# Gate logits from the two fp32r halves of h^T, with split gate weights, in the projection's bank and later in the step

**Trace summary.** The page is one execution under the profiler, slowest core; times in us unless marked ns, Lnnn a source line. Parts: engine busy times, 40 slices in busy tenths (PEclk is TensorE's granted clock), DMA queues, the critical chain, the costliest instruction groups (busy, mean ns, idle before and its releaser), DMA issues.

```text
span 383.4 us, 7460 instructions
## 1 busy us (share of the span) xinstructions
PE 364.8 (95%) x2086; PEld 305.7 (80%) x2086; DVE 298.7 (78%) x1088; ACT 213.8 (56%) x598; POOL 226.5 (59%) x284
## 2 busy tenths in 40 slices
PE   6698499999999999999999999999999999999996
PEld 5477378888888888888888888888888888888884
DVE  1568799899776898887786877986776898776676
ACT  3667366466555655665466656655656566534340
POOL 1265454855665557747655656929646677556684
PEclk9989699999999999999999999999999999999999
DMA  7866433333423324333323332332423332200000
GB/s 180 254 205 175 146 106 105 117 99 91 139 79 107 109 83 131 99 123 108 105 80 96 102 118 89 111 119 65 131 77 115 88 96 71 64 26 27 26 28 27
DMA packets 29016, 39.48 MB, mean 103 GB/s; under 512 B 2832, under 2 KB 24848, under 8 KB 28976
## 3 DMA queue, kind: packets, MB, share of 16 engines
q1 hardware_dynamic: 28688, 38.74, 34.0%
q10 hardware_dynamic: 288, 0.28, 0.3%
HBM read 31.67 MB, written 3.67 MB: 92 GB/s over the span
## 4 chain that ended last, share of the span: by engine, by line
PE 84%; DVE 7%; DMA 4%; issue 2%; POOL 1%; ACT 1%; SPq 0%; DVEq 0%; ACTq 0%; POOLq 0%
PE bank_m L357 39%; PE bank_h L462 10%; PE bank_q L357 10%; PE bank_s L397 9%; PE bank_q L433 6%; PE bank_t L470 3%; DMA x_in<-in_x 2%; PE bank_t L406 2%; PE bank_t L440 2%; PE bank_er L449 1%; DMA xt<-x 1%; DVE xt L591 1%; DVE hc_junk L713 1%; PE bank_er L411 1%; DVE wp L662 1%
## 5 line engine op out<-in xcount | busy, mean ns | idle before, releaser
L489 ACT ACTIVATE o_act<-bank_m,w 128x256 f32<-128x256 f32 x162 | 67.9, 470 | 58.3 <-PE bank_m L357 58.0
L357 PE MATMUL bank_m<-wexp_hi,hT_hi 128*128 128x512 f32 x224 | 91.3, 408 | 0.0
L357 PE MATMUL bank_m<-wexp_lo,hT_hi 128*128 128x512 f32 x224 | 88.5, 395 | 0.0
L357 PE MATMUL bank_m<-wexp_hi,hT_lo 128*128 128x512 f32 x224 | 88.5, 395 | 0.0
L770 POOL TENSOR_TENSOR f_lo<-f,f_hi 128x224 fp32r<-128x224 f32 x32 | 21.6, 674 | 56.5 <-ACT f_hi L559 56.4
L462 PE MATMUL bank_h<-aT,c_in 125*128 125x112 f32 x384 | 50.6, 284 | 0.0
L357 PEld LDWEIGHTS bank_m<-wexp_lo,hT_hi 128*128 128x128 f32 x224 | 42.1, 188 | 10.2
L397 PE MATMUL bank_s<-cT,qT 128*112 128x375 f32 x128 | 47.4, 494 | 1.2 <-ACT qT L540 1.2
L357 PEld LDWEIGHTS bank_m<-wexp_hi,hT_hi 128*128 128x128 f32 x224 | 42.2, 188 | 7.5
L357 PEld LDWEIGHTS bank_m<-wexp_hi,hT_lo 128*128 128x128 f32 x224 | 42.3, 189 | 7.3
L462 PEld LDWEIGHTS bank_h<-aT,c_in 125*128 125x128 f32 x384 | 47.9, 201 | 0.0
(11 more groups left out here) (94 smaller groups left out, 840.2 us busy)
## 6 DMA issues: line engine op xcount, KB each, us to landing
cT<-in_ctx_t SPq DMA_DIRECT2D x32, 375.0 KB, 4.4
c_in<-in_ctx SPq DMA_DIRECT2D x32, 375.0 KB
x_in<-in_x SPq DMA_DIRECT2D x32, 112.0 KB, 2.3
out_x<-xt SPq DMA_DIRECT2D x28, 128.0 KB, 3.2
wexp<-in_We SPq DMA_DIRECT2D x8, 256.0 KB, 4.4
wqv<-in_W_qv SPq DMA_DIRECT2D x1, 1024.0 KB, 12.4
xt<-x SPq DMA_DIRECT2D x8, 112.0 KB, 2.2
xt<-x SPq DMA_DIRECT2D x8, 96.0 KB, 2.1
```

The source lines that it names most:

```text
L357: mm = pe.matmul(dst, lhs[a], rhs[b], start=first and n == 0, stop=last and n == 2)
L489: ins = act.activation(o_act[t % 2][:, 2 * (u - 1) + j, :], bank_m[n % 3][:, j * D:(j + 1) * D], ACT.Copy, scale=w8[:, t, 2 * u + j:2 * u ...
```

**Starting point.**

- time, median of 3: 384.94 us (384.01 to 384.95)
- the profiled execution: 385.18 us, its span 383.4 us
- PE (TensorE) busy: 364.8 us, 95%
- DVE (VectorE) busy: 298.7 us, 78%
- ACT (ScalarE) busy: 213.8 us, 56%
- POOL (GpSimd) busy: 226.5 us, 59%
- granted TensorE clock, mean: 0.986
- chain that ended last: PE 84%, DVE 7%, DMA 4%

**Task.**

```python
def _L0_ffn_ref(x, Wg, We):
    logits = jnp.einsum('btd,de->bte', x, Wg)          # Wg: 256 x 8
    gate = jax.nn.softmax(logits, axis=-1)
    top_val, top_idx = jax.lax.top_k(gate, K)          # K = 2
    top_w = top_val / (jnp.sum(top_val, axis=-1, keepdims=True) + 1e-09)
    x_experts = jnp.einsum('btd,edm->btem', x, We)     # We: 8 x 256 x 256
    x_sel = jnp.take_along_axis(x_experts, top_idx[..., None], axis=2)
    return jnp.sum(x_sel * top_w[..., None], axis=2)
x = x + jnp.tanh(g_xattn[0]) * _L0_xattn_ref(_layernorm(x, axis=-1), ctx_1024, ...)
x = x + jnp.tanh(g_ffn[0]) * _L0_ffn_ref(_layernorm(x, axis=-1), Wg, We)
```

**Change tried.** The gate weights are split once, at step 0, into a high half (ScalarE) and a low half (VectorE), side by side in wg2, 16 columns. Per tile four fp32r products (hT_hi and hT_lo, two feature halves each, by 16 columns) replace the fp32 products with wg. They write columns 256 to 271 of bank_q rather than bank_t, and come after slot 2. VectorE adds the two groups of eight columns into lg, from which max and max_index now read; this group of operations moves behind VectorE's slot 2. The split into hT_hi and hT_lo moves earlier on VectorE and GpSimd. Waits change accordingly.

```diff
-        LG_COL = CT * L
+        LG_COL = D
 PE:
-                    wait(pe, s_idx, sum(1 for f_ in front if f_ < s))
                     for i in range(CT):
                         mm = pe.transpose(bank_t[0:SP, i * L:(i + 1) * L], a_norm[...], ident[0:L, 0:L])
...
+                    wait(pe, s_lg_add, sum(1 for f_ in front if f_ < s))
                     for k in range(KD):
                         split_product(bank_q[0:L, 0:D], (hq_hi[:, k, :], hq_lo[:, k, :]),
...
                 if s > B:
                     slot(s, 1)
-                if t >= 0:
-                    pe.wait_ge(s_hT, t + 1)
-                    for k in range(KD):
-                        mm = pe.matmul(bank_t[:, LG_COL:LG_COL + E], hT[t % 2][:, k, :], wg[:, k, :], start=k == 0, stop=k == KD - 1)
-                    mm.then_inc(s_lg, 1)
                 if s <= B:
                     slot(s, 1)
                 slot(s, 2)
+                if t >= 0:
+                    if t == 0:
+                        pe.wait_ge(s_wg2, 1)
+                    pe.wait_ge(s_hT_hi, t + 1)
+                    pe.wait_ge(s_hT_lo, t + 1)
+                    pe.wait_ge(s_x2, min(s - 1, B))
+                    wait(pe, s_lg_add, t)
+                    for n in range(2 * KD):
+                        half = (hT_hi if n < KD else hT_lo)[t % HR]
+                        mm = pe.matmul(bank_q[:, LG_COL:LG_COL + 2 * E], half[:, n % KD, :], wg2[:, n % KD, :],
+                                       start=n == 0, stop=n == 2 * KD - 1)
+                    mm.then_inc(s_lg, 1)
                 slot(s, 3)
 ACT:
-                    wait(act, s_lg, t - 1)
                     wait(act, s_hT_lo, t - 1)
                     act.copy(hT[t % 2][:, :, :], bank_t[:, 0:KD * P]...).then_inc(s_hT, 1)
...
+                    act.copy(wg2[:, :, 0:E], wg[:, :, :]).then_inc(s_wg_hi, 1)        # step 0
 DVE:
-                if has(s - 1):
-                    combined_weight(s - 1)
                 if t >= 0:
                     dve.wait_ge(s_hT, t + 1)
                     wait(dve, s_unit, UNITS * (t - HR + 1))
                     dve.tensor_copy(hT_hi[t % HR][:, :, :], hT[t % 2][:, :, :]).then_inc(s_hT_hi, 1)
+                if has(s - 1):
+                    combined_weight(s - 1)
                 if has(s - 1) and t >= 0:
                     products_of_attention(s - 1)
+                slot(s, 1)
+                if s + 1 in front and s < B:
+                    stats_tile(front[s + 1])
+                slot(s, 2)
                 if t >= 0:
                     dve.wait_ge(s_lg, t + 1)
-                    dve.max(top[:, t, :], bank_t[:, LG_COL:LG_COL + E]).then_inc(s_top, 1)
+                    wait(dve, s_idx, t - 1)
+                    dve.tensor_reduce(lg[t % 2][:, :], bank_q[:, LG_COL:LG_COL + 2 * E].rearrange("l (j e) -> l e j", j=2),
+                                      AX.X, ALU.add).then_inc(s_lg_add, 1)
+                    dve.wait_ge(s_lg_add, t + 1)
+                    dve.max(top[:, t, :], lg[t % 2][:, :]).then_inc(s_top, 1)
                     dve.wait_ge(s_top, t + 1)
-                    dve.max_index(top_idx[:, t, :], top[:, t, :], bank_t[:, LG_COL:LG_COL + E]).then_inc(s_idx, 1)
+                    dve.max_index(top_idx[:, t, :], top[:, t, :], lg[t % 2][:, :]).then_inc(s_idx, 1)
                 if s in group_end_steps:
                     ...
                     gate_top(group_end_steps[s])
-                slot(s, 1)
-                if s + 1 in front and s < B:
-                    stats_tile(front[s + 1])
-                slot(s, 2)
                 slot(s, 3)
 POOL:
-                slot(s, 1)
-                if has(s - 1):
-                    pool.wait_ge(s_f_hi, s)
-                    low(f_lo[:, :, :], f[:, :, :], f_hi[:, :, :], s_f_lo)
                 if t >= 0:
                     pool.wait_ge(s_hT_hi, t + 1)
                     low(hT_lo[t % HR][:, :, :], hT[t % 2][:, :, :], hT_hi[t % HR][:, :, :], s_hT_lo)
+                slot(s, 1)
+                if has(s - 1):
+                    pool.wait_ge(s_f_hi, s)
+                    low(f_lo[:, :, :], f[:, :, :], f_hi[:, :, :], s_f_lo)
```

More of the change, by code:

```diff
@@ L108, in gated_cross_attention_moe @@
         bqv_rows = rows[0:L, 3 + D:3 + 2 * D]
+        wg2 = sb("wg2", [P, KD, 2 * E], F32R)
+        lg = [sb(f"lg{p}", [P, E]) for p in range(2)]
         act_zero = sb("act_zero", [1, 1])
@@ L256, in gated_cross_attention_moe @@
         s_lg = sem("s_lg")
+        s_lg_add = sem("s_lg_add")
+        s_wg_hi = sem("s_wg_hi")
+        s_wg2 = sem("s_wg2")
         s_top = sem("s_top")
@@ L759, in _ @@
                     dve.tensor_scalar(tgb[:, :], bqv_rows[:, :], tg[0:L, 0:1], None, ALU.mult).then_inc(s_tgb, 1)
+                    dve.wait_ge(s_wg_hi, 1)
+                    dve.tensor_tensor(wg2[:, :, E:2 * E], wg[:, :, :], wg2[:, :, 0:E].bitcast(F32), ALU.subtract).then_inc(s_wg2, 1)
         @block.gpsimd
@@ L811, in _ @@
                     low(wqv_lo[:, :, :], wqv[:, KD:3 * KD, :], wqv_hi[:, :, :], s_wqv_split)
+                if t >= 0:
+                    pool.wait_ge(s_hT_hi, t + 1)
+                    low(hT_lo[t % HR][:, :, :], hT[t % 2][:, :, :], hT_hi[t % HR][:, :, :], s_hT_lo)
                 slot(s, 1)
@@ L815, in _ @@
                     low(f_lo[:, :, :], f[:, :, :], f_hi[:, :, :], s_f_lo)
-                if t >= 0:
-                    pool.wait_ge(s_hT_hi, t + 1)
-                    low(hT_lo[t % HR][:, :, :], hT[t % 2][:, :, :], hT_hi[t % HR][:, :, :], s_hT_lo)
                 slot(s, 2)
```

**Predicted.** TensorE was taken to bound the kernel from about 50 us on. 384.9 - 0.5 (28 tiles) + 1.1 (later end) = 385.5, shaded to 385.2 us for a cheaper fp32r weight load; range 382.8 to 387.2 us.

**Effect.** New time over old: 1.014, so slower.

The changed kernel took 390.0 us, the median of four runs (388.57 to 390.17). The kernel before took 384.48 us beside it (383.62 to 384.95). The ratio is 1.014, with a 95% interval of 1.0111 to 1.0168: slower by about 5.5 us, where 385.2 was predicted. The profiled execution took 390.05 us, its span 388.3 us (383.4 before).

A forecast was written before the change was run, and what follows sets the result against it.

The forecast's parts named there:

- TensorE bounds the kernel: From about 50 us on: TensorE's products follow without a gap; other engines' work counts only if TensorE or the last chain waits.
- Four fp32r products of 16 columns cost about what four fp32 ones of 8 cost: Logit products of each tile: four fp32r at 0.08 to 0.10 us each, 0.32 to 0.40 us, against 0.36 us for fp32.
- the saving that was forecast: Logit products on TensorE: 28 tiles together were put at -0.5 us.
- In the middle nothing waits, so 28 tiles change by -1 to +1 us: All 28 tiles: only the exchanged logit products count on TensorE, -1 to +1 us, put at -0.5 us.
- The wait that the change removes, ahead of the attention's transposes, cost nothing: Ahead of the transposes: the wait that disappears cost nothing before, so its removal was given no gain.
- The end gets about 1.1 us longer: Last tile: logits wait for GpSimd's low half until 372.88, so the eight last additions begin about 1.1 us later.
- 1.5 forecast: Last tile: max starts near 373.5 instead of 372.00, 1.5 us later.
- 1.1 forecast: Last tile: the eight last additions, which began at 376.65 and end the kernel, begin about 1.1 us later.
- ScalarE's exponential was no longer held up: Last tile: the exponential at 373.35 had been about 0.4 us late behind an eviction and may win that back.
- The rival named as strongest: Logit products: 0.06 us each instead of 0.09 saves 3.4 us in 28 tiles, giving 382.6 us; chance of faster 0.24.

**Why the prediction was wrong.**

The main cause is that TensorE, the engine that bounds this kernel, stands still at the new logit products until GpSimd has written the low half of h^T. The old products needed only hT. In the changed kernel's trace eight of 28 tiles wait, 5.8 us together. With the low half left out of the logits, and everything else as changed, the kernel took 385.88 us instead of 390.0, so 4.1 of the 5.5 us lost hang on that wait.

Point by point:

- **TensorE bounds the kernel, so only its products and its waits count.** Right. VectorE's busy time grew from 298.7 to 305.9 us, and with nearly all stalls of the middle taken out (logits behind slot 3 below step 32) the trace was 0.12 us behind the kernel before at tile 24.
- **Four fp32r products of 16 columns cost about what four fp32 ones of 8 cost.** Right: 0.34 against 0.36 us per tile, and the same 4.66 us with the expert products around them. In the kernel with the logits behind slot 3 in the middle, the lag shrank by 0.29 us from tile 9 to tile 24, 0.02 us per tile, or 0.5 us over 28 tiles, the saving that was forecast.
- **In the middle nothing waits, so 28 tiles change by -1 to +1 us.** This step failed. The -0.5 us put for 28 tiles held no term for a wait of TensorE on the new operand: the prediction read the low half's arrival only at the last tile and supposed it in time at all the others. From tile 2 to tile 27 the changed kernel fell behind by 3.0 us, in jumps at the tiles whose logits start 0.1 us after the low half ends. Placing the logits one unit later in the middle, with all work kept, gave 387.88 us. The trace of the kernel before could have warned: its low half ended 2.3 to 7.5 us after the tile's logits started, and the logits moved back by only one or two units of 1.4 us. The new order of the split made up most of that, but not at every tile: at tile 4 of the changed kernel VectorE came to the high half 3.3 us after hT was complete, and TensorE stood still for 0.92 us.
- **The wait that the change removes, ahead of the attention's transposes, cost nothing.** Right by the trace of the kernel before, which lists no wait of TensorE there. The new order of the split costs nothing by itself either: put alone into the kernel before it gave 384.07 us against 384.49, and the interval of the ratio (0.9968 to 1.0018) holds 1.
- **The end gets about 1.1 us longer, because the last tile's logits wait for the low half.** Right in size and in its main path, but two of its terms were off and made up for each other. Counted from tile 27's transposes, max came 2.3 us later (1.5 forecast), yet VectorE's additions began only 0.96 us later (1.1 forecast), as the chain between them got shorter; ScalarE's exponential was no longer held up, as forecast. What was not forecast is that TensorE itself stood still for 1.46 us at these logits, so that its last product ended 1.6 us later and the last two additions waited for it. The span ended 1.15 us later.
- **The rival named as strongest, 382.6 us by a quicker fp32r pace of 0.06 us a product,** did not come: the pace is 0.085 us. The rival to name was a wait of TensorE for the new operand.

In the traces the sum is 0.70 us behind at tile 2, 3.0 us more up to tile 27, with the 0.02 us that each tile saves already taken off, and 1.15 us from there to the end: 4.9 us of span, where the medians differ by 5.5 us.

The first part, at the start, stays open. TensorE waits 1.31 us for the low half at tile 0. From tile 0's transposes to tile 1's the changed kernel took 12.8 us, the kernel before 10.6 us and the one with the low half left out of the logits 11.2 us. In the same place TensorE's granted clock was at 0.5, 1.2 GHz instead of 2.4, for 10.2 us in all four kernels that wait for the low half at tile 0, and for 3.4 to 6.8 us in the three that do not, so products at half clock may be part of that loss. That the standstill makes this stretch longer is not shown. There is one trace of each kernel, and runs of the kernel before had mean clocks from 0.973 to 0.987. The traces of the seven kernels also lay from 2.34 us ahead to 1.59 us behind at tile 2, and the one furthest ahead has about the same median as the kernel before (384.07 against 384.49 us). The start of the kernel therefore moves by more than the change does to it.

Of the 1.4 us left when the low half was not waited for, the trace has 0.9 us in its span, nearly 0.8 of it after tile 27. What a last tile with its logits in the old place would give was not tried.

The Trainium skill bears on one more kernel, with the high half copied ahead of slot 0, which took 391.07 us. "SBUF — State Buffer", section "SBUF: two separate sides", says that a VectorE operation with two SBUF inputs and a GpSimd operation that reads SBUF take turns at a port pair that one of them holds for its whole length. The trace agrees in the length: at tile 3 the low half took 1.69 us beside VectorE's two wp operations of 0.87 us together, against 0.73 us undisturbed, and 1.69 is near 0.73 + 0.87. It does not agree in the order: the section lets whichever starts first keep the pair, and by the records GpSimd's subtraction had started first (80.04 against 80.28 us) and was the one held up. The measurement decides.

"TensorE: Matmul & The Clock Gate", section "LDWEIGHTS (loading the stationary operand)", puts a weight load at its column count divided by 1.2 in nanoseconds, which for 128 columns is an estimate of 107 ns. Here the products with 128-column weights and 16 moving columns follow each other at 0.34 / 4 = 0.085 us, quicker than that estimate, and the measurement decides.

**What to carry to other kernels.**

When a product is moved or rewritten on the engine that bounds the kernel, list for every new operand who writes it and when it arrives, in every kind of step, not in one; an operand that comes through two other engines (copy on VectorE, subtraction on GpSimd) arrives as late as the queues in front of both. The prediction looked at the last tile alone, and seven others waited too. A later place in the step helps in the middle, where other units cover it (the logits behind slot 3 there gave 387.88 us instead of 390.0), and hurts at the end, where in-order engines hold the next tile behind it (391.78 us with all logits behind slot 3). Moving the producer forward is no sure cure either: with the high half copied ahead of slot 0 the kernel took 391.07 us, as the second engine was then busy with its own queue or slowed by the first.

**What the runs showed that was not expected.**

- An fp32r product of 16 columns needs 0.085 us with a full weight load, so split fp32r logits with twice the columns are as cheap as fp32 ones on TensorE: 0.34 us for four.
- GpSimd's subtraction of 128 x 256 took from 0.72 to 1.71 us by what VectorE did at the time. Beside the combined weight (wp) in the changed kernel it took 0.90 us, and the two wp operations went from 0.87 to 1.34 us.
- The reverse happens too: VectorE's h took 1.34 us beside an addition of GpSimd, in the kernel with all logits behind slot 3, and 0.41 us at the same tile of the kernel before.
- A wait for another engine can be listed as "issue", so for nothing that the profile shows: five of the changed kernel's waits at the logits, 2.0 us, are. The start 0.10 us after the low half's end, the same at every such tile, shows the true releaser.
